# Setup of an audio tower kernel on one core: padding rows cleared on two engines, folds ahead of the bias addition, and h evictions released tile by tile

### Which function is being tuned?

```python
D = _dct_ortho_basis(512)
h = jnp.einsum('bfh,kh->bfk', frames, D)                 # frames: (256, 32, 512)

x = _layernorm(_layernorm(h), ln_g, ln_b)                # attention, 8 heads of 64, 4 points of 3
q_s, k_s, v_s = heads(x @ wq + bq), heads(x @ wk + bk), heads(x @ wv + bv)
q_p, k_p = points(x @ wqp + bqp), points(x @ wkp + bkp)
logits = einsum(q_s, k_s) * 64 ** -0.5 - (qsq[..., :, None] + ksq[..., None, :] - 2 * dot) * pscale
h = h + (softmax(logits) @ v_s).reshape(b, l, c) @ wo + bo

z = _layernorm(h)
mem = jnp.sum(z[..., 0][..., None] > BINS, axis=-1)      # 7 bins, 8 weights
h = h + z @ W[mem]                                       # written there as a sum over k of sel * (z @ W[k])
```

### Which lines change?

There are four edits. The padding rows of `qf` are still cleared by GpSimd, those of `kf` now by VectorE behind its split of `wv`; GpSimd then waits until all four clearings are done. The clearing of `prob_t` moves from GpSimd to VectorE, behind the split of `wo`. In block 0, GpSimd folds tiles 2 and 3 of block 1 ahead of the bias addition instead of behind it (in the other blocks the order stays). ScalarE's eviction of `h` waits, for each tile t, until `hb` of the same tile of the block before is made; it waited at tile 0 for all four tiles.

```diff
--- before.py
+++ after.py
@@ -309,6 +309,12 @@
         ps_out = sc[0][0:POINTS, 0, 0, 0:1]
         value_out = sc[1][:, :, :, :].rearrange("p t h k -> p (t h k)")
 
+        def clear_pads(engine, f):
+
+            for parity in range(2):
+                pad = point_rows(parity) + 32
+                engine.memset(f[pad:pad + 32, parity::2, :], 0.0).then_inc(rows_zero, 1)
+
         @block.sync
         def _(sp):
 
@@ -443,14 +449,8 @@
             pool.wait_ge(ps_mm, 1)
             pool.wait_ge(vb_ready, 1)
             pool.wait_ge(table_cleared, 32)
-            for f in (qf, kf):
-                for parity in range(2):
-                    pad = point_rows(parity) + 32
-                    pool.memset(f[pad:pad + 32, parity::2, :], 0.0).then_inc(rows_zero, 1)
-
-            pool.wait_ge(split_low, SPLITS)
-            pool.wait_ge(bias_done, 1)
-            pool.memset(prob_t[:, :, :, :], 0.0).then_inc(prob_t_zero, 1)
+            clear_pads(pool, qf)
+            pool.wait_ge(rows_zero, 4)
 
             def add_bias(a, first):
                 for t in range(T):
@@ -484,10 +484,13 @@
                 if nxt and not first:
                     fold_tile(i + 1, 0, False)
                     fold_tile(i + 1, 1, False)
-                add_bias(i, first)
+                if not first:
+                    add_bias(i, first)
                 if nxt:
                     fold_tile(i + 1, 2, False)
                     fold_tile(i + 1, 3, False)
+                if first:
+                    add_bias(i, first)
                 if not first:
                     scatter_ids(i - 1, second)
                 if nxt:
@@ -585,8 +588,9 @@
             def h_out(a, t, first):
 
                 act.wait_ge(dct_mm, a * T + t + 1)
+                if not first:
+                    act.wait_ge(hb_ready, T * (a - 1) + t + 1)
                 if t == 0 and not first:
-                    act.wait_ge(hb_ready, T * a)
                     act.wait_ge(z_ready, T * a)
                 act.activation(h[:, t, :].rearrange("p (m two) -> p two m", two=2),
                                ro[t % 2][:, :].rearrange("p (two m) -> p two m", two=2), ACT.Copy)\
@@ -818,6 +822,11 @@
                     .then_inc(fixed_src, 1)
             dve.wait_ge(split_high, 6)
             dve.tensor_tensor(wv_l[:, :, :], raw_v[:, :, :], wv_h[:, :, :], ALU.subtract).then_inc(split_low, 1)
+            dve.wait_ge(split_low, SPLITS - 1)
+            dve.wait_ge(fixed_src, 2)
+            dve.wait_ge(vb_ready, 1)
+            dve.wait_ge(table_cleared, 32)
+            clear_pads(dve, kf)
 
             def project_setup():
 
@@ -825,6 +834,9 @@
                 dve.tensor_tensor(out_bias[:, :], bo_b[:, :], value_out, ALU.add).then_inc(bias_done, 1)
                 dve.wait_ge(split_high, SPLITS)
                 dve.tensor_tensor(wo_l[:, :, :], raw_o[:, :, :], wo_h[:, :, :], ALU.subtract).then_inc(split_low, 1)
+                dve.wait_ge(split_low, SPLITS)
+                dve.wait_ge(bias_done, 1)
+                dve.memset(prob_t[:, :, :, :], 0.0).then_inc(prob_t_zero, 1)
 
             def shift(i, t):
```

### What did one profiled run look like?

The page is one execution under the profiler, slowest core; times in us unless marked ns, Lnnn a source line. Parts: engine busy times, 40 slices in busy tenths (PEclk is TensorE's granted clock), DMA queues, the critical chain, the costliest instruction groups (busy, mean ns, idle before and its releaser), DMA issues. The chain is left out here.

```text
span 1434.7 us, 29879 instructions
## 1 busy us (share of the span) xinstructions
PE 1338.6 (93%) x11086; PEld 1078.5 (75%) x11087; DVE 754.2 (53%) x1600; ACT 547.4 (38%) x855; POOL 515.8 (36%) x653
## 2 busy tenths in 40 slices
PE   3789999999999999999999999999999818999997
PEld 2577778787878887787878787878787617888876
DVE  3527273645555463737372737364553646555554
ACT  2434444444444444443444444444443331111111
POOL 3324141515151514142332415151513034656654
PEclk9799999999999999999999999999999968999999
DMA  9131312213040404040303132231205144444443
GB/s 223 20 44 45 38 48 35 58 23 70 10 80 0 80 9 70 15 65 29 51 29 51 42 38 54 26 66 14 51 0 111 61 147 127 146 157 156 157 146 102
DMA packets 51821, 96.59 MB, mean 67 GB/s; under 512 B 13822, under 2 KB 14206, under 8 KB 51786
## 3 DMA queue, kind: packets, MB, share of 16 engines
q1 hardware_dynamic: 34146, 59.88, 21.2%
q0 software_dynamic: 13712, 35.82, 8.1%
q10 hardware_dynamic: 3928, 0.40, 0.3%
HBM read 49.14 MB, written 35.78 MB: 59 GB/s over the span
## 5 line engine op out<-in xcount | busy, mean ns | idle before, releaser
L1087 PE MATMUL qk_out<-z_t_high,wqk_high 128*128 128x512 f32 (+1 forms) x640 | 265.2, 414 | 6.7 <-DVE z_t_low L774 6.3
L1087 PE MATMUL qk_out<-z_t_high,wqk_low 128*128 128x512 f32 (+1 forms) x640 | 254.6, 398 | 0.0
L1087 PE MATMUL qk_out<-z_t_low,wqk_high 128*128 128x512 f32 (+1 forms) x640 | 253.9, 397 | 0.0
L1087 PE MATMUL row_out<-w_ffn_halves,z_t_high 128*128 x568 | 184.2, 406 | 4.7 <-DVE result L1044 2.6
L651 ACT ACTIVATE q_features<-qk_out,bias_scalar 64x512 f32<-64x512 f32 x128 | 87.5, 683 | 165.7 <-PE qk_out L1087 160.5
L1087 PEld LDWEIGHTS qk_out<-z_t_high,wqk_high 128*128 128x128 f32 (+1 forms) x640 | 118.2, 185 | 39.8 <-DVE z_t_low L774 8.6
L756 DVE BATCH_NORM_STATS2 stat<-h 128x6 f32<-128x512 f32 x64 | 44.4, 694 | 192.1 <-ACT h L591 192.1
L1087 PEld LDWEIGHTS qk_out<-z_t_high,wqk_low 128*128 128x128 f32 (+1 forms) x640 | 118.0, 184 | 32.4
L1087 PEld LDWEIGHTS qk_out<-z_t_low,wqk_high 128*128 128x128 f32 (+1 forms) x640 | 118.9, 186 | 26.1 <-issue 0.2
L498 POOL TENSOR_TENSOR prob<-prob,prob_scale 128x256 f32<-128x256 f32 x64 | 39.5, 617 | 242.7 <-DVE prob_scale L847 242.7
L858 DVE STREAM_TRANSPOSE prob_t<-prob 32x256 f32<-32x256 f32 x256 | 111.5, 436 | 27.7 <-POOL prob L498 24.5
(11 more groups left out here) (142 smaller groups left out, 2691.8 us busy)
## 6 DMA issues: line engine op xcount, KB each, us to landing
h_rows<-h SPq DMA_DIRECT2D x64, 257.0 KB, 2.9
samples<-in_x SPq DMA_DIRECT2D x64, 128.0 KB
w_ffn_halves<-in_L_ffn_W SPq DMA_DIRECT2D x8, 1024.0 KB, 7.5
samples<-in_x SPq DMA_DIRECT2D x64, 120.0 KB
q_features<-v SPq DMA_DIRECT2D x65, 96.0 KB
k_features<-v SPq DMA_DIRECT2D x65, 96.0 KB
gathered<-h_rows,index_now POOLq DMA_INDIRECT x71, 3.4
out<-result,index_now POOLq DMA_INDIRECT x71, 2.9
```

What stands on the lines that cost most here:

```text
L1087: last = pe.matmul(out_ap, w, m, start=n == 1, stop=n == 3 * len(pairs))
```

### What were the times without the change?

| | before |
|---|---|
| median of 3 runs | 1441.08 us |
| lowest, highest | 1436.92, 1442.2 us |
| profiled execution, its time | 1436.47 us |
| its span in the trace | 1434.7 us |
| mean granted TensorE clock | 0.974 |
| busy: PE, DVE, ACT, POOL | 1338.6 us (93%), 754.2 us (53%), 547.4 us (38%), 515.8 us (36%) |

### What happened to the run time?

New time over old: 0.9958, so close to no change.

| | before | after |
|---|---|---|
| median of 20 runs each | 1437.88 us | 1430.28 us |
| lowest, highest | 1433.92, 1442.2 us | 1426.35, 1440.95 us |
| profiled execution: time, span | 1436.47, 1434.7 us | 1428.48, 1426.7 us |
| mean granted TensorE clock there | 0.974 | 0.976 |

The ratio of the runs after to those before is 0.9958, 95% interval 0.9944 to 0.9972: about 6.0 us less (4.0 to 8.0). The kernel is faster, by 0.42%. With 20 runs the median of before is 1437.88 us, where three runs had 1441.08.

A forecast was written before the change was run, and what follows sets the result against it. The prediction took TensorE to bound the kernel. A removed wait of 7.08 us plus 1.45 us of regained clock made 8.5 us, so 1441.1 - 8.5 = 1432.6 us, range 1428 to 1437.5.

The forecast's parts named there:

- The wait goes entirely: Block 0, TensorE's wait for GpSimd's fold of tile 2 of block 1: all 7.08 us goes.
- The clock comes back as well, 1.45 us: Behind that wait, about 2.9 us of work at granted clock 0.50 takes half as long: 1.45 us more back.
- The sum, 7.08 + 1.45 = 8.5 us: Whole kernel: removed wait plus regained clock, 8.5 us off 1441.1 us, giving 1432.6 us.
- a small part may return as a wait of the first scores: Some 5 us later, first scores need the point rows by DMA behind the fixed rows; no size given.
- start up to 3.7 us earlier too: Setup of block 0: the fixed rows' DMAs, ahead of the point rows, start up to 3.7 us earlier.
- What holds GpSimd ahead of the fold: Before the change: padding rows 7.3 us, DMA of fixed rows 5.69 us, prob_t 1.81 us, bias 4.92 us.
- The move of prob_t takes nothing off the path: Clearing prob_t on VectorE instead of GpSimd was claimed to take nothing off the path.
- The eviction by tile: First eviction of h waits for one tile of the bias, about 1.2 us, not four; no gain stated.
- The way named by which the kernel would not get faster: First scores, released by the point rows rather than TensorE, take most of the gain back; median 1439 us.
- the class to which it gave 0.31: Whole kernel: time within 0.5% of before, chance 0.31; faster by over 0.5% had 0.66, slower 0.03.

### Why was the prediction right, and where its sum was too large?

**The main cause.** In the setup TensorE stood for 7.08 us in front of the third fold transpose of the second block, because GpSimd had the bias addition, the clearing of `prob_t` and all padding rows ahead of that fold. After the change the fold starts at 60.25 us instead of 76.00 and TensorE finds it ready at 70.12 us. That is the measured gain: counted from the start of the query clearing, the first score maximum of block 0 comes at 40.88 us instead of 48.49, 7.61 us earlier, and in the two profiled executions the rest of the span is the same (1330.0 against 1330.3 us). With the bias addition put ahead of the folds again, and all else of the change kept, the wait was back at 3.83 us and 4.8 of the 7.6 us were lost.

**The wait goes entirely: right.** No row of TensorE names the fold there any longer.

**The clock comes back as well, 1.45 us: right.** The prediction took the 2.9 us of work at half clock behind the wait as work that would take half as long. Before, the granted clock fell from 1.00 to 0.50 during the 7.08 us wait, and the work from the transposes to the first scores took 83.57 - 77.46 = 6.11 us. After, it stays at 1.00 and the same work takes 74.92 - 70.12 = 4.80 us (the wait of 1.07 us in front of the scores left out): 1.31 us, where 1.45 was forecast. The two levels are those that the Trainium skill gives in "TensorE: Matmul & The Clock Gate", section "What's actually happening": a gate that lets either half or all of the pulses of a 2.4 GHz clock through, by how busy the array has been. The trace agrees: 0.50 and 1.00 in all stretches but those in which it changes.

**The sum, 7.08 + 1.45 = 8.5 us: too large by 1 us.** The missing term was in the text but not in the sum: "a small part may return as a wait of the first scores". It did return, 1.07 us. So 7.08 + 1.31 - 1.07 = 7.32 us, and with 0.16 us, because products that don't wait start before the recorded end of the one ahead, 7.48 us at the first scores (27.69 - 20.21); 0.13 us more lie between these and the first score maximum. The wait is for the point rows, which DMAs bring into the query and key features: in SyncE's queue their eight DMAs stand behind the four of the fixed rows, which wait for the padding rows. The last of them was issued at 70.47 us and the scores started 5.52 us later. When all padding rows were left to GpSimd, the last issue and the first scores both moved back (scores by 2.91 us, 5.44 us behind the issue) and the wait grew to 3.47 us. The size of this wait is that of one execution: with `prob_t` put back on GpSimd, or the eviction put back to waiting for all tiles, it was 0.38 and 0.65 us with the first scores at the same place (20.11 and 20.18 us), because TensorE itself came later.

**What the earlier folds set off as well.** Before, the last DMA of the point rows was issued at 73.52 us, and the semaphore records of that trace have it landed at 78.28 us, 4.76 us later; no row of TensorE shows it, as TensorE came 10 us behind that issue. By that landing the rows would have been there at 70.47 + 4.76 = 75.23 us after the change. They landed at 75.79 us, 5.32 us behind the issue, and the scores started 0.20 us behind the landing. What lies behind them in SyncE's queue had moved up: the loads of the samples of block 2 wait for the folds, and were issued 5.43 us behind the last point rows before and 1.04 us behind them after. Where these loads came late (before, and with the folds put back behind the bias addition) the point rows took 4.76 and 4.81 us to land; in the six kernels where they came 1.04 to 1.20 us behind, 5.19 to 5.32 us. So about half of the 1.07 us fits loads that the earlier folds released; no run moved the loads alone, so that share isn't shown by itself.

**The fixed rows "start up to 3.7 us earlier too": 3.0 us.** Counted from the query clearing the fixed rows' DMAs were issued at 4.42 us instead of 7.39, because VectorE needs longer for its two clearings than GpSimd: 4.5 us from the end of its work before to its last clearing's end, against 3.66.

**What holds GpSimd ahead of the fold: one cause was misread.** The prediction said that GpSimd stood 5.69 us for the DMA of the fixed rows, as the profile's row names it. The program waits there, ahead of the clearing of `prob_t`, for VectorE's low half of `wo`, which ended at 66.59 + 2.29 = 68.88 us, and the clearing started at 68.94, when the last of the fixed rows was still on its way (it landed at 71.00 us). With that clearing put back to GpSimd and the rest of the change kept, the row names `wo_low` as releaser. It changed nothing of the sum, since the fold passed all of it.

**The move of prob_t takes nothing off the path: right. The eviction by tile was left without a price.** The prediction said only that the eviction waits for one tile of the bias, about 1.2 us; it started 1.39 us behind the bias addition. With either edit undone alone, the first score maximum stayed within 0.1 us. But the parts don't add up. On top of before, the fold order alone gave 2.13 us, the eviction by tile with it 4.64 us, and the clearings on two engines with both 7.61 us. Alone, the fold order leaves three waits of TensorE (1.34, 1.93 and 0.95 us), and behind the third the clock fell to 0.50 for 3.4 us of work; without that third wait it stayed at 1.00 (one execution of each). The clearings on two engines take 3.0 us off the first scores, and undone alone they cost 5.45 us, since TensorE's wait of 3.47 us took the clock down with it.

**The way named by which the kernel would not get faster**, that the point rows instead of TensorE release the scores and take most of the gain back, had the right mechanism and the wrong size: it took back 1.07 of 8.5 us.

**The total.** Forecast was 1432.6 us (1428 to 1437.5) from a median of before of 1441.1 us; measured was 1430.28 us. The 2.3 us between them are 3.2 us by which the median of before stood too high (it is 1437.88 us with 20 runs), less 0.9 us by which the sum was larger than the 7.6 us between the medians; that the two errors work against each other is luck. The ratio gives 6.0 us (4.0 to 8.0), which holds the 7.6 us of the trace and not the 8.5 of the sum. In relative terms the kernel came out 0.42% faster (0.28 to 0.56%), below the 0.5% to which the prediction gave 0.66 and in the class to which it gave 0.31, though the interval reaches over the line.

### What carries over to other kernels?

When a wait goes, work out at once which transfer or engine ends last at the next place where the waiting engine meets others, and put that into the sum: here 1.07 of 8.5 us came back 5 us later. Look also at what the earlier work releases: here folds that end sooner let large loads start close behind the small DMAs that the scores need, and these landed some 0.5 us later, which fits all eight kernels but was not tried alone. Short waits of TensorE are to be counted together: taking one of 0.95 us away was worth 2.51 us, and leaving one of 3.47 us at the first scores (all padding rows on GpSimd) moved the first score maximum by 2.5 us more than the scores, because of the work at half clock behind it. And a part of a change that is worth nothing when undone alone can be worth a third of the gain when the parts are added in another order, so both directions are tried before it is called useless.

### What did the runs show of the hardware?

- The granted clock didn't fall through waits of 1.07 us alone, nor of 1.47 and 1.99 us some 5 us apart, and fell through 1.34, 1.93 and 0.95 us (at 81.4 us), through 3.47, 3.83 and 7.08 us. Work behind it stayed at 0.50 for 3.4 us after the three short waits and for 5.9 us after the one of 3.47 us (80.1 to 86.0 us), but only for 3.2 us after 3.83 us and 2.9 us after 7.08 us: the longer wait didn't cost more clock. Each of these is one execution.
- VectorE clears 32x2048 float32 values no faster than GpSimd: its rows read 1.76 us but its two clearings start 2.24 us apart, GpSimd's two take 3.66 us together. The Trainium skill, "VectorE: DVE Perf Modes", section "Zero memsets can be issued as uint32 (trn2)", has a memset at one cycle per element whatever the type; with that page's 0.96 GHz it is an estimate of 2048 / 0.96 = 2.13 us, which the distance of the starts comes near to and the rows' own length doesn't.
- The two engines cleared side by side without slowing each other: GpSimd's two took 3.66 us beside VectorE and 3.67 us with VectorE mostly idle. The Trainium skill, "SBUF — State Buffer", section "Who interferes with whom", says that a VectorE instruction with at most one SBUF input, outside the two-port modes, doesn't contend with GpSimd; the trace agrees.
- From the issue of the last point-row DMA, of 96 KB like the eleven ahead of it, to its landing took 5.19 to 5.32 us in the six kernels in which the loads of samples followed 1.04 to 1.20 us behind, and 4.76 and 4.81 us in the two in which they followed 5.4 to 5.5 us behind. The scores that wait for it started 5.42 to 5.52 us behind the issue.
